# Last stage of an attention kernel: the q projection as one plain float32 matmul instead of three matmuls on split halves

**Profiler page.** One profiled execution on the slowest core, in us unless ns is written; L12 is line 12 of the kernel. 1 busy time (PEld: TensorE's weight loads), 2 busy tenths in 40 slices (PEclk: granted clock), 3 DMA queues, 4 the chain that ended last, 5 costly groups with the idle time before them and its releaser, 6 DMA issues. The chain is left out here.

```text
span 1360.6 us, 30826 instructions
## 1 busy us (share of the span) xinstructions
PE 1266.3 (93%) x9633; PEld 1054.1 (77%) x9633; DVE 1127.2 (83%) x2018; ACT 717.0 (53%) x1355; POOL 742.0 (55%) x655
## 2 busy tenths in 40 slices
PE   3999999999999669999999999999999979999999
PEld 3999999999999558788888888888888765555554
DVE  4787878788878659999999999999999747777776
ACT  2666666666666435566555555555565433333332
POOL 3333333333333169878888888888888523333331
PEclk8999999999999879999999999999999989999999
DMA  5378778768787699977767777778776236666663
GB/s 159 106 213 256 222 214 263 234 205 261 221 256 217 202 271 274 257 238 225 213 230 213 223 237 231 214 246 250 218 227 212 82 104 204 207 209 208 204 206 115
DMA packets 221650, 290.71 MB, mean 214 GB/s; under 512 B 15952, under 2 KB 165968, under 8 KB 209328
## 3 DMA queue, kind: packets, MB, share of 16 engines
q1 hardware_dynamic: 221616, 290.29, 70.4%
HBM read 188.80 MB, written 119.54 MB: 227 GB/s over the span
## 5 line engine op out<-in xcount | busy, mean ns | idle before, releaser
L778 POOL TENSOR_TENSOR rim<-halo,zero 32x384 f32<-32x384 f32 x384 | 450.2, 1172 | 117.1 <-PE ps_dw L829 64.9
L828 PE MATMUL ps_dw<-own,taps 128*128 128x256 f32 x768 | 234.9, 388 | 47.4 <-DVE raw_stage L1005 24.7
L924 ACT COPY own<-raw_stage 128x512 f32<-128x512 f32 x192 | 214.1, 1133 | 39.3 <-DMA raw_stage<-raw_qkv 22.2
L829 PE MATMUL ps_dw<-rim,taps 128*128 128x256 f32 x768 | 230.3, 382 | 0.0
L984 DVE COPY rim<-raw_stage 32x448 f32<-32x448 f32 x192 | 206.3, 1074 | 2.6
L828 PEld LDWEIGHTS ps_dw<-own,taps 128*128 128x128 f32 x768 | 132.2, 192 | 68.5 <-issue 57.1
L525 POOL TENSOR_TENSOR x_lo<-x_in,x_hi 128x512 fp32r<-128x512 f32 x64 | 81.5, 1274 | 175.6 <-ACT x_hi L476 175.6
L829 PEld LDWEIGHTS ps_dw<-rim,taps 128*128 128x128 f32 x768 | 147.2, 192 | 20.4
L982 DVE COPY rim<-raw_stage 32x448 f32<-32x448 f32 x192 | 148.9, 776 | 10.7 <-DMA raw_stage<-raw_qkv 4.8
L534 POOL TENSOR_TENSOR x_lo<-x,x_hi 128x512 fp32r<-128x512 f32 x64 | 82.3, 1286 | 112.2 <-ACT x_hi L504 112.2
L1199 PE MATMUL ps_p<-q_over_den,fold 128*128 128x512 f32 x256 | 126.7, 618 | 0.0
(11 more groups left out here) (149 smaller groups left out, 2898.8 us busy)
## 6 DMA issues: line engine op xcount, KB each, us to landing
taps<-in_taps SPq DMA_DIRECT2D x48, 1024.0 KB, 8.3
raw_stage<-raw_qkv SPq DMA_DIRECT2D x48, 1024.0 KB, 6.6
raw_qkv<-raw_stage SPq DMA_DIRECT2D x15, 3072.0 KB, 12.4
halo<-side_pixels SPq DMA_DIRECT2D x92, 191.2 KB
x_in<-in_x SPq DMA_DIRECT2D x64, 256.0 KB, 3.8
x_steps<-x SPq DMA_DIRECT2D x64, 256.0 KB, 3.6
q_aggregated<-raw_stage SPq DMA_DIRECT2D x16, 1024.0 KB, 6.2
raw_stage<-q_aggregated SPq DMA_DIRECT2D x64, 256.0 KB, 3.6
```

Of the source, the lines that this page charges most:

```text
L778: pool.tensor_tensor(dst[part, :, :, tiles], src[part, 2 * k:2 * k + 2, :, tiles], zero[part, 0].unsqueeze(1).unsqueeze(1).unsqueeze(1).to ...
L828: pe.matmul(ps_dw[k % 2][:, c, :], taps[s][:, 0, 2 * k + c, :], own[k][:, c, :], start=True, stop=False)
L829: mm = pe.matmul(ps_dw[k % 2][:, c, :], taps[s][:, 1, 2 * k + c, :], rim[k][:, c, :], start=False, stop=True)
L924: act.copy(own[k][:], raw[s][:, :, 2 * k:2 * k + 2].rearrange("p t c -> p c t")).then_inc(own_done, 1)
```

**Old kernel.**

| what | value |
|---|---|
| median of 3 runs | 1361.56 us (1359.79 to 1363.72) |
| profiled execution | 1362.37 us, span 1360.6 us |
| granted TensorE clock, mean | 0.985 |
| TensorE (PE) busy | 1266.3 us, 93% |
| VectorE (DVE) busy | 1127.2 us, 83% |
| GpSimd (POOL) busy | 742.0 us, 55% |
| ScalarE (ACT) busy | 717.0 us, 53% |

**Task.**

```python
qkv = einsum('oc,bchw->bohw', w_qkv, x)
agg = ...                                  # depthwise 5x5, then grouped 8x8, of qkv
ms = concatenate([qkv, agg], axis=1)       # 32 heads of q, k, v with d = 8
q, k, v = relu(ms[q]), relu(ms[k]), pad(ms[v], 1.0)
kv = einsum('bhnd,bhne->bhde', k, v)
out = einsum('bhnd,bhde->bhne', q, kv)
att = out[..., :-1] / (out[..., -1:] + 1e-15)
p = einsum('oc,bchw->bohw', w_proj, att)   # then batch norm
return x + p
```

**Modification.** The last stage forms q with one plain float32 matmul from the loaded step. The cast on ScalarE, the subtraction on GpSimd, their tiles and semaphores are gone; TensorE waits for the load itself. A float32 copy of the q weights is made in the preparation. GpSimd keeps only the copies of the folded weights, which it now makes as soon as a tile is free.

```diff
@@ preparation, ScalarE
             act.copy(keep["key_bias"][:], ps_g[:, C:C + 1])
+            act.copy(keep["wq_t"][:], wqkv_t[:, 0:C])
             act.copy(keep["wqkv_hi"][:], wqkv_t[:]).then_inc(upper, 1)
@@ last stage, TensorE
-            def project(n, j):
-
-                pe.wait_ge(x1_lo_done, n + 1)
+            def project(n, it, j):
+
+                pe.wait_ge(x1_loaded[j % BATCH_STEPS], 16 * (batch(it, j) + 1))
                 if past(n, 1):
                     pe.wait_ge(q_out, n)
-                pe.matmul(ps_q[:], keep["wqkv_hi"][:, 0:C], x1_hi[:, j % 2, :], start=True, stop=False)
-                pe.matmul(ps_q[:], keep["wqkv_lo"][:, 0:C], x1_hi[:, j % 2, :], start=False, stop=False)
-                pe.matmul(ps_q[:], keep["wqkv_hi"][:, 0:C], x1_lo[:, j % 2, :], start=False, stop=True).then_inc(q_mm, 1)
+                pe.matmul(ps_q[:], keep["wq_t"][:], x1[j % BATCH_STEPS], start=True, stop=True).then_inc(q_mm, 1)
@@ last stage, ScalarE
-            def x1_upper(n, it, j):
-                act.wait_ge(x1_loaded[j % BATCH_STEPS], 16 * (batch(it, j) + 1))
-                if past(n, 2):
-                    act.wait_ge(q_mm, n - 1)
-                act.copy(x1_hi[:, j % 2, :], x1[j % BATCH_STEPS]).then_inc(x1_hi_done, 1)
-
             def slot(it, j):
                 n = PAIR * it + j
-                (ix, jx), (id_, jd) = back(it, j, -1, PAIR), back(it, j, 1, PAIR)
-                if within(ix, LOOPS):
-                    x1_upper(n + 1, ix, jx)
+                id_, jd = back(it, j, 1, PAIR)
@@ last stage, GpSimd
-            def x1_lower(n, j):
-                pool.wait_ge(x1_hi_done, n + 1)
-                pool.tensor_tensor(x1_lo[:, j % 2, :], x1[j % BATCH_STEPS], x1_hi[:, j % 2, :].bitcast(F32), ALU.subtract).then_inc(x1_lo_done, 1)
-
@@
-            def slot(it, j):
-                n = PAIR * it + j
-                ix, jx = back(it, j, -1, PAIR)
-                if within(ix, LOOPS):
-                    x1_lower(n + 1, jx)
-                if j % BATCH_STEPS == 5 and within(batch(it, j) + 1, B):
-                    take_fold(batch(it, j) + 1, 1 - j // BATCH_STEPS)
-
-            x1_lower(0, 0)
@@
             take_fold(0, 0)
-            for j in range(PAIR):
-                slot(0, j)
-            with pool.Fori(1, LOOPS - 1) as it:
-                for j in range(PAIR):
-                    slot(it, j)
-            for j in range(PAIR):
-                slot(LOOPS - 1, j)
+            take_fold(1, 1)
+            with pool.Fori(1, LOOPS) as it:
+                for i in range(2):
+                    take_fold(2 * it + i, i)
```

More of the change, by code:

```diff
@@ L1078, in phase_c @@
         q2 = [spare[:, BATCH_STEPS - AHEAD + j, :] for j in range(BATCH_STEPS)]
-        x1_hi, x1_lo = sb("x1_in_hi", [P, 2, STEP], F32R), sb("x1_in_lo", [P, 2, STEP], F32R)
         q1 = sb("q1", [P, 4, STEP])
@@ L1104, in phase_c @@
         sums_ready, fold_ready = sem("sums_ready"), sem("fold_ready")
-        x1_hi_done, x1_lo_done = sem("c_x1_hi_done"), sem("c_x1_lo_done")
         q_mm, q_out = sem("q_mm"), sem("q_out")
@@ L1205, in slot @@
                 if within(it, LOOPS):
-                    project(n, j)
+                    project(n, it, j)
                 if within(i2, LOOPS):
@@ L1264, in slot @@
                     act.activation(den[:, jd % 2, :], ps_den[:, 0:P], ACT.Identity, bias=eps[:, 0:1]).then_inc(den_out, 1)
-            x1_upper(0, 0, 0)
             act.wait_ge(own_turned, 1)
@@ L1391, in build @@
             "wqkv_hi": sb("wqkv_hi", [P, QKV], F32R), "wqkv_lo": sb("wqkv_lo", [P, QKV], F32R),
+            "wq_t": sb("wq_t", [P, C]),
             "pw": sb("pw", [P, 2 * HEADS * D]),
```

**Outcome.** Run time went up by 0.68%.

| | before | after |
|---|---|---|
| median (6 runs each) | 1360.19 us (1357.72 to 1363.72) | 1371.84 us (1368.49 to 1373.41) |
| profiled execution, span | 1362.37 us, 1360.6 us | 1372.3 us, 1370.5 us |
| granted TensorE clock, mean | 0.985 | 0.984 |

The ratio is 1.0068, with a 95% interval of 1.0051 to 1.0086: the changed kernel is slower by about 9.2 us (6.9 to 11.7 us). The two medians differ by 11.65 us, at the upper end of that interval, and the profiled spans by 9.9 us. The predicted 1372.5 us lies 0.7 us from the measured median.

A forecast was written before the change was run, and what follows sets the result against it. The prediction took TensorE's stream to bound the last stage: 64 steps at 0.17 us more make 10.9 us, and 1361.6 + 10.9 gives 1372.5 us, with up to 1.1 us of vanishing waits left out. Range 1368.0 to 1376.5 us.

The forecast's parts named there:

- TensorE limits the stage, ScalarE and GpSimd are off the path: Last stage: TensorE is busy all 50.00 us between 1200 and 1250 us; removing the cast and subtraction frees idle engines only.
- The price of the two forms on TensorE: Projection in each last-stage step: three split matmuls cost 0.78 us, two plain records with turnaround 0.95 us, 0.17 us more.
- The turnaround of 0.09 us stays: Last stage, between the projection and the next matmul group: about 0.09 us, counted for the plain form too.
- The range, 1368.0 to 1376.5 us: Whole kernel: lower end if the turnaround vanishes, loss 5 us; upper end if the precision change hid more overlap.
- a turnaround that belongs to the split form alone: Last-stage projection: the turnaround might vanish with the plain form, leaving a loss of 5 us, hence the lower bound of 1368.
- hidden overlap: Whole kernel: if the change of precision hid more overlap, the time goes to 1376.5 us.
- 64 steps pay 0.17 us, 10.9 us in all: Last stage: each of 64 steps takes 0.17 us more on TensorE, 10.9 us in all.
- Up to 1.1 us of waits for GpSimd's lower half disappear: Last stage, TensorE: two waits, at most 1.1 us in all, disappear, one at the stage's start; set against the loss.
- The extra weight copy costs nothing: Before the first stage: the extra weight copy falls into idle time of ScalarE and counts as nothing.

**Why the prediction was right.**

The main cause is TensorE's longer stream. Once the last stage's pipeline is full, TensorE is busy without a gap at full granted clock (50.00 of 50 us between 1200 and 1250 us, in both kernels), and the change replaced three float32r matmuls of 512 columns, 3 x 0.23 us, by one plain float32 matmul of two records, 2 x 0.43 us. With the 0.09 us between the end of that stream and the start of the next group, the turnaround, which follows either form, the projection went from 0.78 to 0.95 us. The step went from 3.84 to 4.01 us, and the median of the kernel from 1360.19 to 1371.84 us (ratio of the runs 1.0068, 1.0051 to 1.0086; the profiled spans differ by 9.9 us, of which 60 steps of 0.163 us make 9.80). With the plain matmul in place of the three and all split work kept, the kernel took 1370.87 us against 1361.33 us (ratio 1.0064, 1.0047 to 1.0081), the whole loss; with the three matmuls kept and the split work made for two steps only it took 1362.5 us (ratio 1.0003, 0.9989 to 1.0017), no loss and no gain.

- **TensorE limits the stage, ScalarE and GpSimd are off the path: right.** GpSimd's work in 50 us fell from 17.54 to 0.91 us with no gain. With one float32r matmul in place of three the step fell from 3.84 to 3.38 us, by the 0.46 us of two matmuls, so TensorE was the limit by at least that much. VectorE's instructions kept their lengths when GpSimd went quiet: the two forms of the multiplication by the inverses 688 and 680 ns before, 687 and 680 ns after, the inversion 946 and 945 ns. The Trainium skill, "GPSIMD Engine Reference", section "Key points", says that GpSimd shares its SBUF interfaces with VectorE, with contention when a VectorE instruction has two SBUF inputs or runs in a two-port mode. The trace fits: the multiplication reads one tile from SBUF and one from PSUM, the inversion one tile, and neither became shorter.
- **The price of the two forms on TensorE, 0.78 us for the split and 0.95 us for the plain projection in each step: right.** The price of the plain form was read from the plain output matmuls of the same stage, and the projection streams like them: 0.43 us a record. With the plain matmul issued twice the step grew by another 0.85 to 0.86 us, which is twice 0.43 us and no second turnaround. The Trainium skill, "FP8 and Floating Point Precision", section "TensorE Precision Notes", says that true float32 takes four passes through the array. The trace doesn't show the passes, but the time is near that: 0.86 us in two records is 3.7 times the 0.23 us of a float32r matmul. The split forms three of the products and pays for the one left out with work on engines that have room.
- **The turnaround of 0.09 us stays: right.** It stands between the projection and the spreading of the inverses in both forms (1204.47 to 1204.56 us before; in the changed kernel 0.95 us less twice 0.43 us).
- **The range, 1368.0 to 1376.5 us: its ends are not worked out.** The lower end was put down to a turnaround that belongs to the split form alone. By the prediction's own terms such a loss is 64 x 0.08 = 5.1 us and gives 1366.7 us. For the upper end, hidden overlap, there was no term at all, and no run shows such overlap.
- **64 steps pay 0.17 us, 10.9 us in all: too large by 1.1 us.** Between the first and the last result 60 steps pay 0.163 us each, 9.80 us; the rounding of 0.163 to 0.17 makes 0.4 us of the difference and the four steps the rest. The first four projections run while the pipeline fills, where TensorE waits for other engines anyway; from first projection to first result the time grew by only 0.19 us (11.08 to 11.27 us).
- **Up to 1.1 us of waits for GpSimd's lower half disappear: missed.** The prediction named these waits and left them out of its sum, and it put one of the two at the start of the stage, where both stand (at 1110.2 and 1112.0 us). They became waits for ScalarE's ReLU, 1.0 us in all. While the pipeline fills, the next projection must wait for its PSUM tile, so the wait for the lower half was not the only one that stood there. With the three matmuls on halves made once, where no lower half is waited for, the time from first projection to first result was 10.95 us against 11.08 us, so those waits were worth about 0.1 us.
- **The extra weight copy costs nothing: right by the trace.** ScalarE idles behind it in the preparation, until TensorE's transposed projection weights come. That idle time fell from 1.84 to 1.65 us, by about the 0.20 us that the copy pushed back the cast behind it, and the two copies around the whole stretch start 2.42 us apart in both kernels (9.28 and 11.70 us before, 8.74 and 11.16 us after). That the last stage begins 1.24 us earlier in the changed kernel is scatter as far as is known: in six profiled executions, one of each kernel here, it began between 1095.11 and 1099.14 us, and four of them had the copy.
- **That the total came within 0.7 us is in part luck.** The profiled spans differ by 9.90 us: 9.80 us from steps, 0.19 us from the fill, 1.15 us from the stretch at the stage's start, where the granted clock was lower for longer, less 1.24 us from the stages ahead; the last two nearly cancel and neither was forecast. The forecast set out from 1361.6 us, the median of three runs; from the six-run median of 1360.19 us the same 10.9 us give 1371.1 us. The medians differ by 11.65 us, more than the spans do, and that made up for the term that was too large.

**What to carry to other kernels.**

Where TensorE is full and the other engines have room, a split of float32 into float32r halves can earn its side work: here three float32r matmuls of 0.23 us stand against 0.86 us, 0.17 us for each 512 columns. Removing work from engines off the path brought nothing here; ask first which engine is busy for the whole window, and count only what changes in its stream. Multiply the price of a step by the steps that run in the full pipeline, and look at filling and draining apart.

**What the runs showed of the hardware.**

- The granted clock at the start of the stage differs between executions of kernels whose code there is nearly the same, each profiled once. The windows from 1090 to 1100 us, of the kernel before and of the changed one (the granted clock is the third number from the end, 0.91 and 0.74):

```profile
1090.00:1100.00 10.00, 7.03 (x52) 6.59 (x52) 5.76 (x14) 1.69 (x3) 1.69 (x1) 0.91 0.30 90
```

```profile
1090.00:1100.00 10.00, 7.03 (x43) 6.59 (x43) 5.23 (x14) 1.07 (x2) 0.00 (x0) 0.74 0.40 121
```

In the kernel before it fell to half inside the first matmuls of the stage, near 1098 us, and was back at about 1105 us. In the changed kernel it had fallen before 1096 us and was back at about 1105 us. From the stage's first matmul to the first projection it took 12.50 us there and 11.35 us before, 1.15 us more; the first group of eight matmuls alone took 1.97 us against 1.09 us. With one float32r matmul in place of three it fell a second time, and TensorE ran at half clock from 1110 to 1120 us, 8.59 of 10 us busy, and the time from first projection to first result was 2.59 us longer than in the kernel before, despite less work. Ahead of these falls stand short waits and idle times of 0.2 to 1.8 us on TensorE. The Trainium skill, "TensorE: Matmul & The Clock Gate", section "What's actually happening", describes this clock as a gate of two levels that follows activity. The two levels are seen here; why the second fall comes with one float32r matmul and not in the others, and whether it would come again, no run here settles.
- At full granted clock float32r matmuls of 512 columns follow each other every 0.23 us, a little more than a quarter of the 0.86 us of a plain one. So the plain form costs about 1.25 times the split of three in stream time (0.86 to 0.69 us), and not 4/3.
